# Attention and routing batches of a fused attention + mixture-of-experts kernel: a written-out start and end of the batch loop, and a shorter expert choice without a mask

**Trace summary.** How to read it: one execution, slowest core, us unless ns; L and a number is a source line. 1 busy time by engine, 2 the same in 40 slices (tenths; PEclk the granted TensorE clock), 3 DMA queues, 4 the chain that set the end, 5 groups by cost and what they waited for, 6 DMA issues and landing times.

```text
span 1199.0 us, 29221 instructions
## 1 busy us (share of the span) xinstructions
PE 1019.9 (85%) x6948; PEld 482.1 (40%) x6949; DVE 726.0 (61%) x1453; ACT 774.1 (65%) x1806; POOL 761.8 (64%) x652
## 2 busy tenths in 40 slices
PE   3588998888888898884139999999999999999996
PEld 1222222222222221221026555566566566556663
DVE  2578889989999897862535354554444455444421
ACT  1268878777787785664127666666666676666674
POOL 4523466666666665434656777676777777777776
PEclk8679999999999997887569999999999999999998
DMA  4433434333333332431056878898788898888674
GB/s 138 119 89 112 138 85 121 117 106 116 117 117 116 100 103 77 117 104 34 19 187 156 220 196 213 185 226 213 177 213 212 209 229 196 209 218 203 140 140 89
DMA packets 89700, 176.09 MB, mean 147 GB/s; under 512 B 24340, under 2 KB 41108, under 8 KB 85414
## 3 DMA queue, kind: packets, MB, share of 16 engines
q0 software_dynamic: 38080, 75.58, 29.7%
q1 hardware_dynamic: 51556, 99.80, 26.6%
q10 hardware_dynamic: 4, 0.02, 0.0%
HBM read 118.78 MB, written 61.65 MB: 150 GB/s over the span
## 4 chain that ended last, share of the span: by engine, by line
PE 40%; DVE 21%; issue 15%; DVEq 6%; ACT 6%; ACTq 3%; POOL 2%; DMA 1%; another core or an unknown queue 1%; SPq 0%; POOLq 0%
PE ps L1409 10%; DVE mx L899 10%; PE ps L1370 6%; PE ps L1381 4%; PE ps L1358 4%; DVEq L340 4%; ACTq L340 2%; PE ps L1417 2%; PE ps L1228 2%; DVE w_lo L1159 2%; PE ps L1222 1%; ACT o_raw L665 1%; ACT pr L675 1%; DVE w_hi L1154 1%; POOL expert_rows L543 1%
## 5 line engine op out<-in xcount | busy, mean ns | idle before, releaser
L899 DVE TENSOR_REDUCE mx<-ps 128x2 f32<-128x1024 f32 x256 | 303.3, 1222 | 36.4 <-PE ps L1381 32.9
L675 ACT ACTIVATE pr<-ps 128x512 f32<-128x512 f32 x512 | 279.0, 600 | 63.7 <-PE ps L1358 51.0
L1409 PE MATMUL ps<-w_hi,o_raw 128*128 x1200 | 317.5, 326 | 2.3 <-DVE rope_b L1171 1.8
L649 POOL DMA_INDIRECT out<-v,s_idx x148 | 254.8, 1722 | 100.7 <-issue 43.1
L633 POOL DMA_INDIRECT pr<-normalised_tokens,g_idx x155 | 168.3, 1086 | 58.7 <-issue 24.0
L1409 PE MATMUL ps<-w_lo,o_raw 128*128 x600 | 195.8, 326 | 0.0
L665 ACT ACTIVATE o_raw<-ps 128x1024 f16<-128x1024 f16 (+1 forms) x183 | 175.8, 961 | 2.9 <-PE ps L1370 1.9
L1409 PEld LDWEIGHTS ps<-w_hi,o_raw 128*128 128x128 f16 x1200 | 117.5, 98 | 89.7 <-issue 6.0
L543 POOL DMA_INDIRECT expert_rows<-rows,rowi x128 | 127.3, 995 | 34.7 <-issue 33.1
L1171 DVE SCALAR_TENSOR_TENSOR rope_b<-rope_a,stacks,ps 128x192 f32<-128x192 f32 x150 | 61.8, 412 | 141.6 <-ACT rope_a L787 83.4
L1176 DVE TENSOR_TENSOR rope_s<-rope_b,rope_s 128x128 f16<-128x128 f32 x149 | 43.5, 292 | 170.3 <-issue 115.3
(11 more groups left out here) (161 smaller groups left out, 1508.8 us busy)
## 6 DMA issues: line engine op xcount, KB each, us to landing
stage<-in_expert_w SPq DMA_DIRECT2D x32, 1280.0 KB
stacks<-qk_parts SPq DMA_DIRECT2D x128, 96.0 KB
w_lo<-in_x SPq DMA_DIRECT2D x32, 256.0 KB, 2.8
w_lo<-in_ctx SPq DMA_DIRECT2D x32, 256.0 KB
qk_parts<-qk SPq DMA_DIRECT2D x32, 256.0 KB
qk_parts<-qk SPq DMA_DIRECT2D x32, 128.0 KB
out<-x SPq DMA_DIRECT2D x16, 256.0 KB
normalised_tokens<-x2s SPq DMA_DIRECT2D x16, 256.0 KB
```

Of the source, the lines that this page charges most:

```text
L649: nc.gpsimd.indirect_dma_start(out_rows, bass.IndirectOffsetOnAxis(s_idx[:, s.slot(4), 0:1], 0), y_sb[:, s.slot(4), :], None, bounds_check ...
L675: nc.scalar.activation(pr[:, n % 8, :], bank(f"s{n}"), ACT.Exp, scale=DH ** -0.5).then_inc(exp_done, 1)
L899: V.tensor_reduce(mx[:, b.slot(2), at:at + 3:2, tile], bank(f"m{n}"), AXX, ALU.max).then_inc(mx_done, 1)
L1409: last = mm(ps[:, s.slot(2), 0:2 * INTER], xt[:, s.slot(2), at:at + P], w[:, cols], start=(m == 0), stop=(m == 3 * KT - 1))
```

**Old kernel.**

- the profiled execution: 1200.81 us, span of the trace 1199.0 us
- busy over the span: PE, DVE, ACT, POOL: 1019.9, 726.0, 774.1, 761.8 us
- first 60 us (filling the pipeline): PE, DVE, ACT, POOL: 27.6, 24.5, 11.8, 28.9 us
- 240 to 360 us (the steady loop): PE, DVE, ACT, POOL: 104.2, 109.1, 93.7, 78.6 us of 120
- 560 to 600 us (the end of the first stage): PE, DVE, ACT, POOL: 7.0, 19.6, 6.0, 26.3 us of 40
- 600 to 1180 us (the experts): PE, DVE, ACT, POOL: 544.3, 265.8, 376.5, 422.3 us of 580

**Computes.**

```python
# 16 batches of x (128 channels x 512) and of a context of the same shape; heads 8, head size 16
x = x + cross_attention(layernorm(x), ctx)     # q, k with rotary positions, softmax, output projection
x = x + moe(layernorm(x))                      # 2048 tokens of 512, 32 experts of inner size 192
# moe: logits = t @ gate.T; the 8 highest of 32; softmax of those 8 as weights;
#      out[token] = sum over its 8 experts of weight * down(silu(gate(t)) * up(t))
```

**Patch.** The first turns (numbers -5 to -1) and the two turns at the end (15 and 16) are written out with an order of their own. At the start the first batch is loaded before the constants, twelve matmuls of zeros run first on TensorE, and VectorE instead of GpSimd rotates and splits q and k of the first three batches. At the end the denominators of the last two batches stay on the chip: a matmul with a 0/1 matrix spreads them, VectorE inverts and multiplies. In every turn the expert choice loses instructions on VectorE: the logits are read from PSUM where they are, the indices aren't cast, the mask of the chosen experts is not formed (TensorE adds the 8 choices up instead, 16 small matmuls for 2), and the product with the places is GpSimd's, one turn later, followed by the row numbers on VectorE. The variance's epsilon is added on GpSimd. Six of a batch's eight row scatters stand at the end of GpSimd's turn, two earlier. The plan's running sum over experts is one scan.

```diff
+                near_end = isinstance(it.k, int) and it.count(1) >= NB - 1
...
+                if turn_no == -5:
+                    load_x(bi)
+                    sp.dma_start(pw[:, :, :], proj_w).then_inc(proj_in, 16)
+                    return
+                if turn_no == -4:
+                    load_c(bl)
+                    sp.dma_start(pb[:, :], proj_b).then_inc(turn_in, 16)
+                    sp.dma_start(cf[:, :], const_f).then_inc(turn_in, 16)
+                    load_x(bi)
+                    return
...
-                if bo.live():
+                if bo.live() and not near_end:
                     den_store(bo)
...
+                if turn_no == NB:
+                    normalised_x2(bo)
+                    scatter_rows(br, (0,))
+                    low_of_x2(bo)
+                    scatter_rows(br, (1, 2, 3, 4, 5, 6, 7))
+                    scatter_rows(bo, (0, 1, 2, 3, 4, 5, 6, 7))
+                    return
...
+                if bs.live():
+                    placed_choice(bs)
...
-                scatter_rows(bs, (0, 1, 2))
...
-                scatter_rows(bs, (3, 4, 5))
+                scatter_rows(bs, (0, 1))
...
-                scatter_rows(bs, (6, 7))
+                scatter_rows(bs, (2, 3, 4, 5, 6, 7))
+            def placed_choice(b):
+                gp.wait_ge(chosen_done, b.count(1, 1))
+                gp.wait_ge(cnt_done, b.count(2, 1))
+                need(gp, rt, b.count(4, -1))
+                nc.gpsimd.tensor_tensor(placed[:, :, :], chosen[:, :, :], place[:, :].unsqueeze(1).to_broadcast([P, TOPK, E]), ALU.mult).then_inc(placed_done, 1)
             def normalising(norm, rstd_done, shift_done, b):
-                nc.gpsimd.tensor_tensor(rstd[:, norm:norm + 1], vare[:, norm:norm + 1], cf[:, HALF:HALF + 1], ALU.pow).then_inc(rstd_done, 1)
+                apart(gp)
+                nc.gpsimd.tensor_scalar(vare[:, norm:norm + 1], mv[:, norm, 1:2], EPS, None, ALU.add).then_inc(vare_done[norm], 1)
+                gp.wait_ge(vare_done[norm], b.count(1, 1))
+                apart(gp)
...
+            def first_rope(b, w):
+                dve.wait_ge(turn_mm, b.count(2, w + 1))
+                need(dve, rope_sum, b.count(2, w - 1))
+                V.scalar_tensor_tensor(rope_b[:, w, :], bank("kr" if w else "qr"), pb[:, 2 * w + 1:2 * w + 2], cf[:, SIN:SIN + T], ALU.add, ALU.mult).then_inc(turned, 1)
+                dve.wait_ge(rope_done, b.count(2, w + 1))
+                dve.wait_ge(turned, b.count(2, w + 1))
+                need(dve, qk_lo, b.count(2, w - 1))
+                V.tensor_tensor(rope_s[:, w, :], rope_a[:, w, :], rope_b[:, w, :], ALU.add).then_inc(rope_sum, 1)
+            def first_low(b, w):
+                dve.wait_ge(qk_hi, b.count(2, w + 1))
+                need(dve, stack_stored[w], b.count(32, 0))
+                V.tensor_tensor(qk[:, 2 * w + LO, :], rope_s[:, w, :], qk[:, 2 * w + HI, :], ALU.subtract).then_inc(qk_lo, 1)
...
             def stats(norm, src, sm, b):
+                need(dve, sm, b.count(2))
+                apart(dve)
                 V.bn_stats(stat[:, norm, 0:6], src).then_inc(sm, 1)
-                dve.wait_ge(sm, b.count(3, 1))
+                dve.wait_ge(sm, b.count(2, 1))
                 need(dve, shift2 if norm else shift1, b.count(1))
                 apart(dve)
                 V.bn_aggr(mv[:, norm, :], stat[:, norm, 0:6]).then_inc(sm, 1)
-                dve.wait_ge(sm, b.count(3, 2))
-                V.tensor_scalar(vare[:, norm:norm + 1], mv[:, norm, 1:2], EPS, None, ALU.add).then_inc(sm, 1)
...
-            def read_logits(b):
-                dve.wait_ge(lg_mm, b.count(1, 1))
-                V.tensor_scalar(lg[:, :], bank("lg")[:, 0, 0:E], 1.0 / WSCALE, None, ALU.mult).then_inc(lg_done, 1)
-            def highest(b):
-                n = [0]
+            def chain_of(b, n_before):
+                n = [n_before]
                 def link(i):
                     n[0] += 1
                     i.then_inc(rt, 1)
-                    dve.wait_ge(rt, b.count(10, n[0]))
+                    dve.wait_ge(rt, b.count(4, n[0]))
+                return link
+            def highest(b):
+                link = chain_of(b, 0)
                 need(dve, ex_done, b.count(1))
+                dve.wait_ge(lg_mm, b.count(1, 1))
+                apart(dve)
+                link(V.max(top[:, :], bank("lg")[:, 0, 0:E]))
+                V.tensor_scalar(ntop[:, :], top[:, 0:1], -1.0 / WSCALE, None, ALU.mult).then_inc(ntop_done, 1)
+                return link
+            def highest_index(b, link):
+                V.max_index(topi[:, :], top[:, :], bank("lg")[:, 0, 0:E]).then_inc(lg_done, 1)
                 dve.wait_ge(lg_done, b.count(1, 1))
-                apart(dve)
-                link(V.max(top[:, :], lg[:, :]))
-                V.tensor_scalar(ntop[:, :], top[:, 0:1], -1.0, None, ALU.mult).then_inc(ntop_done, 1)
-                return link
-            def highest_index(b, link):
-                link(V.max_index(topi[:, :], top[:, :], lg[:, :]))
-                link(V.tensor_copy(topf[:, :], topi[:, :]))
-            def choose(b, link):
-                link(V.tensor_tensor(chosen[:, :, :], cf[:, EXPERT:EXPERT + E].unsqueeze(1).to_broadcast([P, TOPK, E]),
-                                     topf[:, :].unsqueeze(2).to_broadcast([P, TOPK, E]), ALU.is_equal))
-            def mask_of(b, link):
+            def choose(b):
                 need(dve, cnt_mm, b.count(1))
-                with nc.allow_low_precision("zeros and ones"):
-                    V.tensor_reduce(mask[:, :], chosen[:, :, :].rearrange("p k e -> p e k"), AXX, ALU.add).then_inc(mask_done, 1)
+                need(dve, placed_done, b.count(1))
+                V.tensor_tensor(chosen[:, :, :], cf[:, EXPERT:EXPERT + E].unsqueeze(1).to_broadcast([P, TOPK, E]),
+                                topi[:, :].unsqueeze(2).to_broadcast([P, TOPK, E]), ALU.is_equal).then_inc(chosen_done, 1)
+            def token_of(b):
+                at = b.count(1, TOKEN)
+                return cf[:, at:at + 1] if isinstance(at, int) else cf[:, bass.ds(at, 1)]
...
             def read_counts(b):
                 dve.wait_ge(cnt_mm, b.count(1, 1))
+                need(dve, placed_done, b.count(1))
                 V.tensor_tensor(place[:, :], bank("cnt")[:, 0, 0:E], counts_before(b), ALU.add).then_inc(cnt_done, 1)
                 V.tensor_tensor(counts_before(b + 1), bank("cnt")[:, 0, E:2 * E], counts_before(b), ALU.add).then_inc(cnt_done, 1)
-            def places(b, link):
+            def placed_choice(b):
+                dve.wait_ge(chosen_done, b.count(1, 1))
                 dve.wait_ge(cnt_done, b.count(2, 1))
-                link(V.tensor_tensor(placed[:, :, :], chosen[:, :, :], place[:, :].unsqueeze(1).to_broadcast([P, TOPK, E]), ALU.mult))
-                link(V.tensor_reduce(topf[:, :], placed[:, :, :], AXX, ALU.add))
-                link(V.tensor_copy(topi[:, :], topf[:, :]))
+                V.tensor_tensor(placed[:, :, :], chosen[:, :, :], place[:, :].unsqueeze(1).to_broadcast([P, TOPK, E]), ALU.mult).then_inc(placed_done, 1)
+            def places(b):
+                link = chain_of(b, 2)
+                dve.wait_ge(placed_done, b.count(1, 1))
+                with nc.allow_low_precision("whole numbers below 2 to the 24"):
+                    link(V.tensor_reduce(topi[:, :], placed[:, :, :], AXX, ALU.add))
                 link(V.tensor_scalar(at_part[:, :], topi[:, :], P - 1, (E * TILES).bit_length() - 1, ALU.bitwise_and, ALU.logical_shift_left))
                 V.scalar_tensor_tensor(rowi[:, b.slot(2), :], topi[:, :], P.bit_length() - 1, at_part[:, :], ALU.logical_shift_right, ALU.bitwise_or).then_inc(rows_done, 1)
                 dve.wait_ge(rows_done, b.count(3, 3))
+            def over_sums(b, g):
+                n = 2 * (b.count(1) - NB + 2) + g + 1
+                dve.wait_ge(sums_mm, n)
+                dve.wait_ge(on_done, 2 * (NB - 2))
+                V.reciprocal(rcb[:, g, :], v_bank[1][:, g, :]).then_inc(over_done, 1)
+                dve.wait_ge(over_done, n)
+                need(dve, y_mm, b.count(1))
+                V.tensor_tensor(o_n[:, g, :], o_raw[:, b.slot(2), g, :], rcb[:, g, :], ALU.mult).then_inc(on_done, 1)
...
+                if turn_no == NB:
+                    over_sums(bo, 1)
+                    link = choice(br)
+                    residual(bo)
+                    stats_of_x2(bo)
+                    weights(br, link)
+                    read_counts(br)
+                    placed_choice(br)
+                    places(br)
+                    first_weights()
+                    return
...
                 maxima(1, 4)
+                if bs.live() and steady:
+                    places(bs)
                 if bo.live():
                     reciprocal(bo)
                 maxima(5, 4)
                 if br.live():
-                    read_logits(br)
-                if br.live():
```

(163 more changed lines are left out.)

268 lines of the change are left out of this document (199 added, 69 removed).

**Forecast.** The prediction took a serial run on VectorE to end each 31 us turn of the steady loop, with TensorE close behind. Start 17, loop 32 and end 19 us sum to 68 us, so 1117 us, range 1085 to 1150.

**Outcome.** New time over old: 0.9879, so faster.

| | before | after |
|---|---|---|
| median of the runs | 1187.06 us (1184.3 to 1190.09) | 1170.18 us (1169.54 to 1177.3) |
| the profiled execution | 1200.81 us | 1177.3 us |
| ratio of the times | | 0.9879, 95% interval 0.9834 to 0.9923 |

A forecast was written before the change was run, and what follows sets the result against it.

The forecast's parts named there:

- the start: First stage's start: x first and VectorE rotating save 5 to 6 us, then some 4 in each of three turns: 17 us.
- the loop: First stage's steady loop: relieving VectorE's serial run at the turn's end saves 2.3 us for 14 turns: 32 us.
- the end: First stage's end: last scaled output some 12 us earlier, plan and scatters behind it lose more: 19 us.
- The prediction's own other side: GpSimd's product and epsilon delay normalisation and rotation 3 us or more a turn: about 1195 us; chance of slower 0.04.

**Why the prediction was right about the direction and wrong about the size.**

**Most of the measured gain is the start.** The kernel went from 1187.06 to 1170.18 us, ratio 0.9879 (0.9834 to 0.9923). The start is 12.6 us shorter, the loop 0.0 us and the end 3.9 us. With the start of the kernel before put back under the new loop and end the kernel took 13.0 us more: 1217.17 for 1204.18 us. (Both figures, and those of the other kernels made from the changed one below, are with run-time bounds on loaded values, which alone lengthen the changed kernel from 1170.18 to 1204.18 us, all of it in the expert stage.) The forecast for the start was 17 us, by x ahead of the constants and rotation on VectorE: the first statistics did come 6.8 us earlier and the second batch's store 14.5 us earlier, but 2 us of that were gone at the first transpose of the maxima. VectorE, which now rotates as well as taking the maxima, is the likely cause; no run shows it.

**The step that failed is the loop.** The prediction took nearly 3 us a turn off VectorE's run at the end of the turn, counted 2.3 us for 14 turns, and put 32 us on it; the loop took 464.9 us before and after. VectorE was relieved as read, from 403.9 to 375.9 busy us over the loop. But that its run at the end of the turn sets the turn was true only with the other engines where they were. In the kernel before GpSimd stood 6.3 us a turn for VectorE's variance. The change moved four scatters of 1.27 us each, 5.1 us, into that gap, and took VectorE's work away on the other side of it, so GpSimd became the later one: it began the second norm 4.6 us after the statistics stood, ScalarE waited 3 us a turn for it, VectorE then 19.0 us in four turns for scores (5.0 before), and GpSimd 22.5 us in four turns for the reciprocals, with which the scaling starts that stands ahead of the scatters. I had read in the diff that the scatters moved and put no price on it. The prediction's own other side, about 1195 us, did have GpSimd hold the normalisation back by 3 us a turn, but through the added product (0.68 us) and epsilon (0.23 us, twice a turn). With both of them still on GpSimd and only the scatters moved, ScalarE's wait was gone; and the loop came out even, not longer, so what the ends won stayed.

With six scatters put ahead of the scaling instead, where GpSimd waits 5 to 6 us anyway, the loop fell from 460.9 to 447.0 us and the kernel from 1204.18 to 1187.66 us. With the choice of the experts (one compare on VectorE) formed four maxima earlier as well, the loop fell to 432.9 us and the kernel to 1173.27 us. That is 32.0 us under the loop of the kernel before (464.9 us), but by a move of the choice that neither the change nor the prediction has; that it equals the 32 us forecast is in part luck. The late scatters held about 14 us; once they were early, three turns in which the choice was held cost another 14 us. The same late scatters put into the kernel before, with its longer run on VectorE, left its loop at 460.0 us (one run; the same first stage took 464.9 and 460.9 us in two executions, so this means no more than "not longer"). So they don't cost by themselves: it is the two parts of the change together.

**The choice is held by GpSimd's tensor operations, in some turns for long.** This 128x256 instruction took 0.42 us in all 16 turns when it fell where GpSimd issues scatters. With the scatters early it fell, in most turns, into four tensor operations of GpSimd in a row. There it took 0.41 to 1.40 us in eight turns, and in three turns 3.44 to 3.53 us, ending 0.3 us after the last operation. The Trainium skill, page "SBUF — State Buffer", section "SBUF: two separate sides", says that VectorE and GpSimd share one port pair as an exclusive lock: a GpSimd operation, or a VectorE operation with two SBUF inputs against a GpSimd operation that reads SBUF, gets it for its whole length if it starts first. This trace agrees, for an instruction with two SBUF inputs, and shows more: in those three turns the choice waited not only for the GpSimd operation under way but for two more that began after it. What decides between a short and a long hold stays open.

**A stall of TensorE costs a second time.** In the kernel after, in the turn that began at 210 us, TensorE stood 1.58 and 0.62 us for exponentials of ScalarE, which had itself waited 3.3 us for GpSimd's shift. The granted clock was 1.00 up to 234.8 us and 0.50, the lower level of 1.2 GHz, from 235.8 to 242.0 us; the mean of the turn was 0.90, and the turn took 34.9 us where the one before it took 30.2 and the one after it 31.0. Matmuls of 512 columns took 0.39 us before the clock fell, and 0.61 us right after. The two matmuls, then a window at the lower clock, then the turn before and this turn:

```profile
234.86 0.39 PE L1672 MATMUL ps<-stacks 49*128 49x512 f16 x1 [1.58 <-ACT pr L775]
235.86 0.61 PE L1672 MATMUL ps<-stacks 49*128 49x512 f16 x1 [0.62 <-ACT pr L775]
```

```profile
235.80:238.00 2.20, 2.14 (x11) 0.33 (x11) 1.07 (x1) 1.56 (x4) 2.20 (x3) 0.50 0.02 2
```

```profile
180.20:210.40 30.20, 26.83 (x191) 8.17 (x189) 25.39 (x38) 24.00 (x48) 21.75 (x25) 1.00 0.39 117
210.40:245.30 34.90, 30.20 (x193) 8.64 (x190) 26.16 (x38) 25.11 (x50) 22.89 (x25) 0.90 0.33 101
```

With early scatters and an early choice the clock stayed at 1.00 in these two turns of 28.7 us each:

```profile
234.60:263.30 28.70, 26.33 (x190) 8.07 (x188) 25.30 (x37) 24.11 (x48) 21.56 (x25) 1.00 0.42 123
263.30:292.00 28.70, 26.33 (x190) 8.06 (x188) 25.28 (x37) 24.10 (x48) 21.54 (x25) 1.00 0.42 123
```

**The end was mis-sized: 19 us forecast, 3.9 us measured.** The forecast had the last batch's scaled output come 12 us earlier by sums on TensorE in place of the trips through DRAM, and the rest by the plan and the scatters behind it. Counted from the last transpose of the maxima that output came 1.2 us earlier. What follows the last product with the values did shrink, by 13.2 us; which part of the written-out end that is due to, no run shows. But the written-out turn 15 has the output projection ahead of the last scores in TensorE's order, and VectorE works out row numbers first, which wait 8.0 us for GpSimd; then it inverts twice, 3.36 us each. TensorE stood 9.1 us, and this stretch took 39.4 us for 30.1. With the inversions put ahead of the row numbers and nothing else, that wait was 1.5 us, the end took 83.7 us for 90.7, and the median was 6.4 us lower (runs from 1191.63 to 1206.58 us).

**Open.** In the profiled pair the expert stage is 7.4 us shorter too (571.9 us for 579.3). The change leaves the instructions of its steps as they are, but it moves the handover to them, which the diff as printed leaves out: the first part of the table of the scattered rows is loaded ahead of the plan's steps and the rest only after the first gathers, and GpSimd's four small stores of `started`, ahead of the first gather before, stand at the kernel's start. No run was made for these. The profiled execution of before lies 14 us above its median, that of after 7 us. In the five kernels made from the changed one, whose edits don't touch it against each other either, it took 599.2 to 604.8 us, so 5.6 us come without a cause that is known.

**What to carry to other kernels.**

Work taken off the engine that ends a turn pays only as far as the next engine's slack, and here, where the change also filled that slack, it paid nothing: read the idle time before each instruction of the other engines as a budget, and charge every moved instruction to it, those "off the path" first. Issue queues of an in-order engine (scatters here) belong where that engine waits anyway. In a written-out drain, keep what waits on another engine behind what is ready.

**What the runs showed of the hardware that was not expected.**

- One 128x256 f32 compare on VectorE took 0.42 us beside GpSimd's scatters, and 0.41 to 3.53 us beside four GpSimd tensor operations back to back; in three turns two operations that began after it went first.
- Reciprocals on VectorE: 0.35 us for 128x32, 3.36 us for 128x512 from PSUM; as an estimate, 6.3 ns for each further element of a row ((3.36 - 0.35) us over 480).
- Run-time bounds on the loaded values of about 150 steps cost 34 us in the changed kernel, by the medians; in the kernel before, one execution with them and one without, the expert stage took 597.5 us for 579.3.
